# Mamba stage with one tile for each sequence, block and state: drive kept in PSUM, C rows spread by DMA, states summed by transposes

## The edit

One tile is now one state of one block of one sequence (128 tiles in all), and the loops are unrolled. Only B is spread by TensorE; the drive is written over the spread B in its PSUM banks (two pairs take turns), and the scan reads it there. The rows of C go to DRAM and come back spread over the partitions by one DMA a tile, so ScalarE copies no C. The products with C are added up in PSUM by eight accumulating transposes a tile, tokens on the partitions; the skip term, made by ScalarE, is added the same way. z is projected with tokens on the partitions too, and the gated sum is turned back before the output projection. For all sequences but the first, GpSimd does softplus' steps that VectorE did; GpSimd also makes the low part of x, and ScalarE scales the first gate. The diff, cut to its core:

```diff
-            def state_step(b, p, n, prev):
-                N = NS * b + n
-                for blk in range(NB if there(b) else 0):
-                    pool.wait_ge(c_copied, N + 1)
-                    pool.wait_ge(scanned, NB * N + blk + 1 + NB)
-                    pool.wait_ge(summed, NB * N + blk + 1)
-                    pool.tensor_tensor(read[:, blk, :], state[:, blk, :], c_all[:, n % 2, :], ALU.mult)\
-                        .then_inc(read_ready, 1)
...
+        DECAYS, STATES, READS, CSLOTS = 3, 3, 2, 3
+        def pair(i):
+            return bank[:, 2 + 2 * (i % 2):4 + 2 * (i % 2), :]
+            def load_c(i):
+                U, b, blk, n = where(i)
...
+                if i >= CSLOTS:
+                    sp.wait_ge(read_ready, i - CSLOTS + 1)
+                sp.dma_start(c_all[:, i % CSLOTS, :],
+                             c_rows[b % 2, n:n + 1, :].to_broadcast([P, L])).then_inc(c_in[i % CSLOTS], 16)
+            def read_state(i):
+                pool.wait_ge(scanned, i + 1)
+                pool.wait_ge(c_in[i % CSLOTS], 16 * (i // CSLOTS + 1))
+                if i >= READS:
+                    pool.wait_ge(summed, i - READS + 1)
+                pool.tensor_tensor(read[:, i % READS, :], state[:, i % STATES, :], c_all[:, i % CSLOTS, :], ALU.mult)\
+                    .then_inc(read_ready, 1)
+            def softplus_first(b, h, blk):
+                q = 4 * b + 2 * h + blk
+                pool.wait_ge(ex_ready, q + 1)
+                pool.tensor_scalar(low_bits[:, :], ex[:, :], 1.0, -1.0, ALU.add, ALU.add).then_inc(delta_steps, 1)
+                pool.wait_ge(delta_steps, 3 * q + 1)
+                pool.tensor_tensor(low_bits[:, :], ex[:, :], low_bits[:, :], ALU.subtract).then_inc(delta_steps, 1)
+            def softplus_second(b, h, blk):
...
+                pool.tensor_tensor(low_bits[:, :], ln[:, :], low_bits[:, :], ALU.add).then_inc(delta_steps, 1)
...
+                pool.tensor_tensor(delta[:, b % 2, blk, cols(h)], delta[:, b % 2, blk, cols(h)], low_bits[:, :],
+                                  ALU.add)\
+                    .then_inc(delta_ready, 1)
+            for i in range(TILES):
+                read_state(i)
+                b, t = divmod(i, PER)
+                if b + 1 < B:
+                    for j in range(2 * HALVES):
+                        if t == 20 + 2 * j:
+                            softplus_first(b + 1, j // 2, j % 2)
+                        if t == 21 + 2 * j:
+                            softplus_second(b + 1, j // 2, j % 2)
...
-                    dve.tensor_tensor(drive[:, blk, :], u[:, p, blk, :], flat(bank[:, TOP:TOP + 2, :]), ALU.mult)\
-                        .then_inc(driven, 1)
...
-                    dve.tensor_tensor_scan(state[:, blk, :], decay[:, n % 2, blk, :], drive[:, blk, :], 0.0,
-                                           ALU.mult, ALU.add).then_inc(scanned, 1)
...
+            def drive(i):
...
+                dve.wait_ge(b_spread, i + 1)
+                dve.tensor_tensor(flat(pair(i)), u[:, b % 2, blk, :], flat(pair(i)), ALU.mult).then_inc(driven, 1)
+            def scan(i):
+                dve.wait_ge(decay_ready, i + 1)
+                dve.wait_ge(driven, i + 1)
+                if i >= STATES:
+                    dve.wait_ge(read_ready, i - STATES + 1)
+                dve.tensor_tensor_scan(state[:, i % STATES, :], decay[:, i % DECAYS, :], flat(pair(i)), 0.0,
+                                       ALU.mult, ALU.add).then_inc(scanned, 1)
+            def gate_mix(b, h, blk, at):
...
+                dve.scalar_tensor_tensor(out=xc[:, b % 2, blk, cols(h)], in0=bank[:, at + 1, :],
+                                         scalar=gates[:, 1:2], in1=xc[:, b % 2, blk, cols(h)],
+                                         op0=ALU.mult, op1=ALU.add).then_inc(xc_ready, 1)
+            def gate_z(U):
...
+                dve.tensor_tensor(gated[:, U % 2, :, :], bank[:, Y:Y + 2, :].rearrange("p k (j d) -> p (k j) d", d=P),
+                                  zsT[:, blk, :, :], ALU.mult).then_inc(gated_ready, 1)
...
-                            last = pe.matmul(bank[:, 4 + 2 * blk + h, :], g.ident[:, :], read[:, blk, cols(h)],
-                                             start=(m == 0), stop=(m == NS - 1))
...
+            def spread(i):
...
+                if i >= 2:
+                    pe.wait_ge(scanned, i - 1)
+                for h in range(HALVES):
+                    last = pe.matmul(pair(i)[:, h, :], pick[:, n:n + 1].to_broadcast([3 * BC, P]),
+                                     bc[:, b % 2, cols(h)], start=True, stop=True)
+                last.then_inc(b_spread, 1)
+            def turn_into_sum(source, first, final):
+                for j in range(TB):
+                    last = pe.matmul(bank[:, Y + j // 4, (j % 4) * P:(j % 4 + 1) * P], source[:, j * P:(j + 1) * P],
+                                     g.ident[:, :], start=(first and j % 4 == 0), stop=final, is_transpose=True,
+                                     skip_group_check=True)
+                return last
+            def accumulate(i):
+                U, b, blk, n = where(i)
+                if n == 0:
+                    if U > 0:
+                        pe.wait_ge(gated_ready, U)
+                    pe.wait_ge(skip_ready, U + 1)
+                    turn_into_sum(skip, True, False).then_inc(skip_summed, 1)
+                pe.wait_ge(read_ready, i + 1)
+                turn_into_sum(read[:, i % READS, :], False, n == NS - 1).then_inc(summed, 1)
...
+            for i in range(TILES):
+                if i > 0 and i + 1 < TILES:
+                    spread(i + 1)
+                jobs(*divmod(i, PER))
+                if i > 0:
+                    accumulate(i - 1)
```

More of the change, by code:

```diff
@@ L422, in mamba_phase @@
         bc_mid = s_.sb("bc_mid", [3 * BC, CH], BF16)
[L423 to L431, removed]
+        c_own = s_.sb("c_own", [BC, CH])
+        ex = s_.sb("ex", [P, CH])
+        ln = s_.sb("ln", [P, CH])
+        low_bits = s_.sb("low_bits", [P, CH])
+        decay = s_.sb("decay", [P, DECAYS, L])
+        state = s_.sb("state", [P, STATES, L])
+        c_all = s_.sb("c_all", [P, CSLOTS, L])
+        skip = s_.sb("skip", [P, L])
+        gated = s_.sb("gated", [P, 2, TB, P])
+        back = s_.sb("back", [P, NB, L])
         read = g.taps_in
@@ L485, in mamba_phase @@
         block = s_.block()
[L490 to L498, removed]
+        c_rows = g.c_rows
         def cols(h):
@@ new lines, in where, with _, store_c @@
+        def where(i):
+            U, n = divmod(i, NS)
+            b, blk = divmod(U, NB)
+            return U, b, blk, n
+        @block.sync
+        def _(sp):
+            def store_c(b, h):
+                sp.wait_ge(c_copied, HALVES * b + h + 1)
+                sp.dma_start(c_rows[b % 2, :, cols(h)], c_own[NS:BC, :]).then_inc(c_stored[h], 16)
+            def load_c(i):
+                U, b, blk, n = where(i)
+                if blk == 0 and n == 0:
+                    for h in range(HALVES):
+                        sp.wait_ge(c_stored[h], 16 * (b + 1))
+                if i >= CSLOTS:
+                    sp.wait_ge(read_ready, i - CSLOTS + 1)
+                sp.dma_start(c_all[:, i % CSLOTS, :],
+                             c_rows[b % 2, n:n + 1, :].to_broadcast([P, L])).then_inc(c_in[i % CSLOTS], 16)
+            for h in range(HALVES):
+                store_c(0, h)
+            for i in range(TILES):
+                load_c(i)
+                b, t = divmod(i, PER)
+                if b + 1 < B:
+                    if t == 19:
+                        store_c(b + 1, 0)
+                    if t == 27:
+                        store_c(b + 1, 1)
+            for h in range(HALVES):
+                sp.wait_ge(c_stored[h], 16 * B)
+            for k in range(CSLOTS):
+                sp.wait_ge(c_in[k], 16 * len(range(k, TILES, CSLOTS)))
@@ new lines, in _ @@
+            rest(0)
+            for h in range(HALVES):
+                make_u(0, h)
+            rest(1)
+            for i in range(TILES):
+                read_state(i)
+                b, t = divmod(i, PER)
+                if b + 1 < B:
+                    for j in range(2 * HALVES):
[3 more added lines that the diff above has]
+                            softplus_second(b + 1, j // 2, j % 2)
+                    if t == 26:
+                        make_u(b + 1, 0)
+                    if t == 29:
+                        make_u(b + 1, 1)
+                if b + 2 < B and t == 14:
+                    rest(b + 2)
@@ L575, in _ @@
         @block.scalar
         def _(act):
[L577 to L586, removed]
@@ L683, in _, with silu_first @@
-            run(act, first, prepare, state_step)
+                act.activation(xn[:, 0, :], g.xnT[:, b, :], ACT.Copy).then_inc(x_hi, 1)
+            def silu_first(b, h, blk, at):
+                q = 4 * b + 2 * h + blk
+                act.wait_ge(conv_ready, 2 * q + 1)
+                if b >= 2:
```

(275 more changed lines are left out.)

498 lines of the change are left out of this document (177 added, 321 removed).

## The computation

```python
x1 = _dwconv_silu(x, conv_w1, conv_b1, 1)
x2 = _dwconv_silu(x, conv_w2, conv_b2, 2)
gate = jax.nn.softmax(conv_gates)
xc = gate[0] * x1 + gate[1] * x2
xT = jnp.swapaxes(xc, 1, 2)
x_dbl = jnp.einsum('bld,ed->ble', xT, W_x)
dt_low, B, C = ...
delta = jax.nn.softplus(jnp.einsum('blr,dr->bld', dt_low, W_dt) + b_dt)
A = -jnp.exp(A_log)

def step(h, inp):
    dlt_t, B_t, C_t, x_t = inp
    dA = jnp.exp(dlt_t[:, :, None] * A)
    h = h * dA + dlt_t[:, :, None] * B_t[:, None, :] * x_t[:, :, None]
    y_t = jnp.einsum('bdn,bn->bd', h, C_t)
    return (h, y_t)
...
y = y + D_param * xT
y = y * jax.nn.silu(jnp.swapaxes(z, 1, 2))
return jnp.einsum('bld,od->blo', y, W_out)
```

## Where the time went without the edit

| what | value |
|---|---|
| time, median of 3 runs | 2255.76 us (2253.95 to 2258.68) |
| time of the profiled execution (its span) | 2253.4 us |
| VectorE busy, whole span | 1561.9 us (69%) |
| VectorE busy, 300 to 450 us and 450 to 600 us | 148.48 and 149.00 of 150 us each |
| TensorE, GpSimd, ScalarE busy, 300 to 450 us | 115.08, 81.84 and 78.67 us |
| TensorE's granted clock, 300 to 450 us | 0.89 |
| DMA, 300 to 450 us | 0 GB/s |
| a 2048 KB load of weights by DMA, issue to landing | 9.8 us (median) |

### One profiled run, no edit

How to read it: one execution, slowest core, us unless ns; L and a number is a source line. 1 busy time by engine, 2 the same in 40 slices (tenths; PEclk the granted TensorE clock), 3 DMA queues, 4 the chain that set the end, 5 groups by cost and what they waited for, 6 DMA issues and landing times. The chain is left out here.

```text
span 2253.4 us, 36007 instructions
## 1 busy us (share of the span) xinstructions
PE 1737.2 (77%) x10122; PEld 1316.8 (58%) x10123; DVE 1561.9 (69%) x2769; ACT 987.3 (44%) x1963; POOL 760.4 (34%) x511
## 2 busy tenths in 40 slices
PE   4667867867866656478844999999999999748883
PEld 2433423423322223377744999899989998737773
DVE  4559999999999976643334767676767676763334
ACT  5465644645653316245523434343434343415552
POOL 0025565564566730267741001001001000037773
PEclk9779988888888978589986999999999999958997
DMA  2000000000000003111130000000000000101114
GB/s 71 0 0 1 0 0 1 0 0 1 0 0 0 0 1 122 38 38 49 49 100 1 1 0 0 0 0 0 0 0 0 0 0 0 37 1 46 49 48 129
DMA packets 45820, 44.07 MB, mean 20 GB/s; under 512 B 7258, under 2 KB 40478, under 8 KB 45248
## 3 DMA queue, kind: packets, MB, share of 16 engines
q1 hardware_dynamic: 34880, 23.62, 3.5%
q0 software_dynamic: 9216, 17.85, 2.8%
q10 hardware_dynamic: 1664, 1.89, 0.3%
HBM read 28.65 MB, written 15.73 MB: 20 GB/s over the span
## 5 line engine op out<-in xcount | busy, mean ns | idle before, releaser
L566 POOL TENSOR_TENSOR taps_in<-mamba_state,mamba_c_all 128x1024 f32<-128x1024 f32 x128 | 375.9, 2954 | 267.1 <-PE mamba_bank L941 193.6
L1668 ACT ACTIVATE attn_probs<-attn_ps_s,attn_neg_max 128x128 f32<-128x128 f32 (+7 forms) x258 | 190.6, 739 | 369.1 <-DVE attn_neg_max L1706 283.5
L786 DVE TENSOR_TENSOR_SCAN mamba_state<-mamba_decay,mamba_drive 128x1024 f32<-128x1024 f32 x128 | 345.3, 2737 | 1.3 <-DVE mamba_drive L779 0.4
L1591 PE MATMUL attn_ps_o<-attn_v,attn_pT 128*128 x2304 | 303.4, 277 | 2.2 <-issue 1.2
L941 PE MATMUL mamba_bank<-taps_in,ident 128*128 128x512 f32 x512 | 292.9, 702 | 6.4 <-POOL taps_in L566 6.4
L1591 PEld LDWEIGHTS attn_ps_o<-attn_v,attn_pT 128*128 128x128 f32 x2304 | 277.6, 192 | 7.7 <-issue 5.7
L1565 PE MATMUL attn_ps_s<-attn_xk,attn_y 128*128 (+1 forms) x1158 | 268.0, 359 | 1.1 <-ACT attn_probs L1668 1.1
L893 PE MATMUL mamba_bank<-mamba_bc,mamba_pick 96*128 96x512 bf16 x256 | 95.1, 460 | 195.6 <-DVE mamba_drive L779 172.2
L1706 DVE TENSOR_REDUCE attn_neg_max<-attn_ps_s 128x1 f32<-128x128 f32 (+7 forms) x258 | 194.1, 752 | 73.1 <-PE attn_ps_s L1567 71.2
L1565 PEld LDWEIGHTS attn_ps_s<-attn_xk,attn_y 128*128 128x128 f32 x1158 | 195.5, 191 | 26.3 <-issue 1.3
L1337 ACT ACTIVATE experts_hT<-experts_ps_h,experts_b 128x128 f32<-128x128 f32 x576 | 164.2, 368 | 103.8 <-PE experts_ps_h L1304 103.8
(11 more groups left out here) (226 smaller groups left out, 2922.2 us busy)
## 6 DMA issues: line engine op xcount, KB each, us to landing
combine_rows<-expert_rows SPq DMA_DIRECT2D x32, 256.0 KB, 5.0
w<-in_w SPq DMA_DIRECT2D x2, 2048.0 KB, 9.8
token_rows<-ln_stage SPq DMA_DIRECT2D x16, 256.0 KB, 2.7
experts_xs<-token_rows,source POOLq DMA_INDIRECT x144, 2.5
expert_rows<-experts_ys,target POOLq DMA_INDIRECT x144, 2.3
x<-in_hidden SPq DMA_DIRECT2D x4, 512.0 KB, 8.9
out_x<-x SPq DMA_DIRECT2D x8, 256.0 KB, 4.1
w_qkv<-in_w_qkv SPq DMA_DIRECT2D x1, 1536.0 KB, 15.3
```

Of the source, the lines that this page charges most:

```text
L566: pool.tensor_tensor(read[:, blk, :], state[:, blk, :], c_all[:, n % 2, :], ALU.mult)\
L786: dve.tensor_tensor_scan(state[:, blk, :], decay[:, n % 2, blk, :], drive[:, blk, :], 0.0, ALU.mult, ALU.add).then_inc(scanned, 1)
L1591: last = pe.matmul(ps_o[:, 0:D], pT[:, s % 2, j * P:(j + 1) * P], v[:, G % 2, j, (s // TB) * D:(s // TB + 1) * D], start=(j == 0), stop=(j ...
L1668: act.activation(probs[:, s % 2, 0:n], ps_s[:, s % 2, 0:n], ACT.Exp, bias=neg_max[:, s % 2:s % 2 + 1], accum_out=row_sum[:, s % 4:s % 4 + ...
```

## Expected

VectorE was taken to set the state loop's time: 481 us of work plus 10, 25 and 10 gives 526 against 657. With prelude and end unchanged, 2256 - 131 = 2125 us, between 2090 and 2170.

## Timing with the edit

Run time went down by 3.6%.

The changed kernel takes 2175.82 us against 2257.22 us for the kernel before: a ratio of 0.964 with a 95% interval of 0.9627 to 0.9654. It is faster, by 81 us; the forecast was 131 us, and the range ended at 2170.

A forecast was written before the change was run, and what follows sets the result against it.

The forecast's parts named there:

- The scan at 2.27 us without collisions: State loop: with drive in PSUM the scan reads one SBUF operand, 2.27 us each, GpSimd's reads near 2.35.
- VectorE's work in the loop, 481 us: State loop: scans and drives 440 us, gate mixes and splits about 26, products with z and final adds 15.
- the 0.7 us that was put down: State loop: estimated time of each of twelve gate mixes with an operand from PSUM, against 2574 ns from SBUF.
- Waits of 45 us beside that work: State loop: 10 us for drive before scan, 25 for softplus steps, 10 for TensorE, taking 481 to 526.
- 10 for TensorE's jobs: State loop: 10 us added to VectorE's work for TensorE's jobs at low clock.
- The first term: State loop: 10 us added because the drive now stands directly before its scan.
- The term for softplus: State loop: 25 us added for the steps in which GpSimd carries softplus beside its reads.
- C spread by DMA is hidden: State loop: 512 KB a tile, about 150 GB/s, below the rate of the weights, so taken as hidden.
- TensorE as the limit, the way to the slower side: State loop: TensorE staying at 1.2 GHz makes the loop 665 us, the kernel 2264; chance of slower 0.04.
- the forecast's 5.2 us a tile: State loop, TensorE at 1.2 GHz: spread, transposes and jobs together come to about 5.2 us a tile.

## Review

### Why the prediction was right in direction and missed its range

**The main cause.** The kernel is 81 us faster because VectorE, which sets the time of the Mamba loop, has 176 us less to do there, and gives 92 of them back as waits. The scans, which no longer collide with GpSimd's reads, make 53 of the 176, other operations that became shorter 43, and work moved to other engines 86; the drives cost 6 more. The drive in PSUM is the part on which the sign hangs: with the drive written to SBUF again and all else of the change kept, the kernel took 2286 us, 110 more than with the change and 1.3% more than before it. There a scan takes 3003 ns on average instead of 2286, because it reads two operands from SBUF beside GpSimd's reads; VectorE has only 71 us less to do in the loop than before the change, and waits 99 more. What the drive in PSUM gives without the other moves was not tried.

**The scan at 2.27 us without collisions: right.** The step said that a scan with one operand from PSUM no longer collides with GpSimd. All 128 took 2285 to 2289 ns. The Trainium skill, page "SBUF — State Buffer", section "Who interferes with whom", says that a VectorE instruction with at most one SBUF input does not contend with GpSimd outside its two-port modes, that one with two SBUF inputs contends with a GpSimd instruction that reads SBUF, and that what they share is an exclusive lock. The trace agrees: 2.29 us with the drive in PSUM; with the drive in SBUF a scan of 3.17 us that ended 2.14 us after the read it met.

**VectorE's work in the loop, 481 us: right.** It measured 470.9 (646.7 before). The gate mixes from PSUM took 749 ns each, near the 0.7 us that was put down; a drive took 1.21 us instead of 1.17.

**Waits of 45 us beside that work: wrong, this is the step that failed.** The sum gave 10 us for the drive directly before its scan, 25 for the steps in which GpSimd does softplus and 10 for TensorE's jobs. VectorE was idle for 105 us of the loop. The first term held: 11.5 us of idle time stand before the scans. The term for softplus was mis-sized: it was worth about 55 us instead of 25. A quarter of a sequence's softplus costs GpSimd 5.7 us (1.92 + 1.27 + 1.27 + 1.26), beside reads of 2.38 us in tiles of 3.5 us, and ScalarE may not start the next quarter until GpSimd has ended the last. ScalarE waited 61.6 us for that, and TensorE and VectorE stood behind ScalarE. The forecast counted GpSimd's extra time and not what stands behind it in the lists of three other engines. With two buffers for the values handed over, the kernel took 2143 us. With GpSimd's softplus cut to one column, which leaves nearly all of the logarithmic term out, and the single buffers kept, it took 2148. With both it took 2119, against 2176 with neither, and VectorE was idle for 50 us of the loop instead of 105. So handoff and load are worth about 57 us of the kernel's time together, about half each. How much of it softplus back on VectorE would recover was not tried.

The rest of the miss lies in other waits for ScalarE and TensorE, for which the forecast had only 10 us, all of it for TensorE's jobs. With GpSimd's softplus load and its handoff both gone, VectorE still waited 17.2 us for ScalarE's part of the gates, which the sum had at nothing, 12.7 for spreads of B and 6.7 for the split of B and C. At the gates ScalarE's list shows a table load of 1.28 us before the result; that these loads cause the waits was not tested. That the kernel with both edits came near the forecast of 2125 us is luck: it hardly does the softplus for which the forecast had put 25 us down.

**C spread by DMA is hidden: right.** A load of 512 KB landed 3.7 us after its issue (median), and none of the idle time before GpSimd's reads ended with one: they waited for VectorE (141.7 us) and TensorE (40.6).

```profile
mamba_c_all<-c_rows SPq DMA_DIRECT2D x128, 512.0 KB, 3.7
```

**TensorE as the limit, the way to the slower side: did not come.** TensorE was busy for 411 of 576 us in the loop, at a mean granted clock of 0.79. In the last sequence (619 to 735 us), where the mean clock was only 0.68, most tiles kept to 3.5 us. The timeline shows eight transposes in the changed kernel, then four wide matmuls in the kernel before, each at the fast and at the slow level of the clock (granted clock 0.98, 0.50, 1.00 and 0.50 there):

```profile
219.71 1.04 PE L937 MATMUL mamba_bank<-ident,taps_in 128*128 128x128 f32 x8
...
264.79 1.97 PE L937 MATMUL mamba_bank<-ident,taps_in 128*128 128x128 f32 x8
```

```profile
445.41 1.88 PE L941 MATMUL mamba_bank<-taps_in,ident 128*128 128x512 f32 x4
...
465.79 3.62 PE L941 MATMUL mamba_bank<-taps_in,ident 128*128 128x512 f32 x4
```

Eight transposes with their weight loads replace two of the wide matmuls, and took little more: 1.04 against 0.94 us at the fast level, 1.97 against 1.81 at the slow one. With the spread of B behind them, 1.01 us at the slow level, that is 3.0 us a tile before TensorE's other jobs; the forecast's 5.2 us a tile were not reached.

### What to carry to other kernels

Look at which operands of VectorE's long instructions lie in SBUF while GpSimd reads: one operand in PSUM made a scan free of GpSimd, and without that the change gained nothing. Work moved from the busiest engine to another must be costed with its handoff: with one buffer between two engines, the lists behind the waiting one stall as well, and here that cost about as much time (32.5 us) as the load of the moved work did (27.4). When a sum of busy times matches and the time does not, look for the waits of the engine that sets it and follow each of them back through the lists.

### What was not expected of the hardware

GpSimd's tensor_scalar with two additions and one tensor operand took 1921 ns for 512 columns, longer than its tensor_tensor with two tensor operands (1266 ns); VectorE does the same operation on 512 columns in 427 ns. A VectorE multiply that reads and writes the same PSUM banks costs about as much as one that writes to SBUF (1212 against 1208 ns).
